# Two graph attention layers on eight cores: attention vectors loaded as one row and spread on the chip, score columns as VectorE products, new order

**Profile.** How to read it: one execution, slowest core, us unless ns; L and a number is a source line. 1 busy time by engine, 2 the same in 40 slices (tenths; PEclk the granted TensorE clock), 3 DMA queues, 4 the chain that set the end, 5 groups by cost and what they waited for, 6 DMA issues and landing times.

```text
span 105.4 us, 2056 instructions; the slowest of 8 cores (104.8 to 105.4 us)
## 1 busy us (share of the span) xinstructions
PE 94.9 (90%) x604; PEld 82.8 (79%) x604; DVE 64.3 (61%) x250; ACT 77.4 (73%) x208; POOL 44.3 (42%) x88
## 2 busy tenths in 40 slices
PE   4999799999699999999999999999999999999700
PEld 4997568986597987876899899999989999976500
DVE  0000342969798748947559867956429755967870
ACT  3200288985939999999999999999999977567000
POOL 4000000174064028067758995394072990034570
PEclk9999999999999999999999999999999999999995
DMA  0799998999400000000000000000000002002022
GB/s 5 207 233 273 294 309 220 310 320 281 146 3 3 0 6 0 0 0 0 3 0 0 6 3 0 0 0 3 6 0 0 0 0 100 6 0 82 21 100 100
DMA packets 8541, 8.01 MB, mean 76 GB/s; under 512 B 593, under 2 KB 8273, under 8 KB 8530
## 3 DMA queue, kind: packets, MB, share of 16 engines
q1 hardware_dynamic: 8384, 7.87, 25.5%
q10 hardware_dynamic: 146, 0.01, 0.1%
HBM read 6.83 MB, written 1.05 MB: 75 GB/s over the span
## 4 chain that ended last, share of the span: by engine, by line
PE 71%; ACT 11%; DVE 9%; issue 4%; POOL 1%; POOLq 1%; DVEq 0%; ACTq 0%
PE PS L1046 13%; PE PS L1036 11%; PE PS L983 9%; PE PS L996 8%; PE PS L960 7%; PE PS L1018 6%; PE PS L1008 4%; PE PS L969 4%; PE PS L1025 3%; ACT PS L380 3%; ACT probB L399 3%; PE PS L935 2%; PE PS L953 2%; PE PS L1055 1%; DVE y L657 1%
## 5 line engine op out<-in xcount | busy, mean ns | idle before, releaser
L290 POOL TENSOR_SCALAR probB<-probB,rdenB 128x256 f32<-128x256 f32 x32 | 14.9, 483 | 13.4 <-DVE rdenB L651 13.3
L399 ACT ACTIVATE probB<-probB,aminB 128x256 f32<-128x256 f32 x32 | 16.1, 541 | 0.0
L1046 PE MATMUL PS<-probTB,VB 128*128 128x256 f32 x64 | 15.9, 381 | 0.0
L380 ACT ACTIVATE PS<-PS,VB 128x256 f32<-128x256 f32 x32 | 12.9, 465 | 0.0
L624 DVE CUSTOM_DVE_ANT_0 probB<-PS,gate_bc 128x256 f32<-128x256 f32 x32 | 12.1, 419 | 0.9 <-ACT PS L380 0.9
L1046 PEld LDWEIGHTS PS<-probTB,VB 128*128 128x128 f32 x64 | 11.3, 190 | 1.1
L257 POOL TENSOR_SCALAR_AFFINE_SELECT gate_bc<-gate_bc 128x128 bf16<-128x128 bf16 x8 | 2.2, 308 | 20.8 <-DVE gate_bc L618 20.8
L983 PE MATMUL PS<-WhB,inhB 128*128 128x260 f32 x32 | 9.7, 302 | 1.1 <-DVE inlB L679 1.0
L373 ACT ACTIVATE VA<-PS 128x258 f32<-128x258 f32 x8 | 3.1, 387 | 10.1 <-PE PS L969 9.8
L996 PE MATMUL PS<-WhC,inhC 128*128 128x258 f32 x32 | 10.3, 321 | 0.0
L412 ACT ACTIVATE probTB<-PS 128x512 f32<-128x512 f32 x16 | 9.3, 611 | 0.6 <-PE PS L1018 0.6
(11 more groups left out here) (105 smaller groups left out, 239.2 us busy)
## 6 DMA issues: line engine op xcount, KB each, us to landing
xTin<-x_t SPq DMA_DIRECT2D x4, 256.0 KB, 6.4
adj_in<-adj SPq DMA_DIRECT2D x4, 256.0 KB, 6.7
xres<-x SPq DMA_DIRECT2D x4, 256.0 KB, 8.1
adjT_in<-adj_t SPq DMA_DIRECT2D x4, 256.0 KB, 8.4
out<-y SPq DMA_DIRECT2D x3, 256.0 KB, 2.1
WTB<-L_gnn_W_t SPq DMA_DIRECT2D x1, 512.0 KB, 9.4
WB<-L_gnn_W SPq DMA_DIRECT2D x2, 256.0 KB, 8.2
WTC<-L_gnn_W_t SPq DMA_DIRECT2D x1, 512.0 KB, 9.1
```

Of the source, the lines that this page charges most:

```text
L290: last = pool.tensor_scalar(p, p, B.rden[t.at][:, k, h:h + 1], 1.0, ALU.mult, ALU.mult)
L380: return nc.scalar.activation(PS[b][:, o:o + N], PS[b][:, 0:N], ACT.Prelu, bias=L.V[t.slot][:, k, h, 1:2], alpha=SLOPE)
L399: last = nc.scalar.activation(p, p, ACT.Exp, bias=B.amin[t.at][:, k, h:h + 1], scale=-1.0, accum_out=den[t.at][:, k, h:h + 1])
L1046: last = nc.tensor.matmul(PS[b][:, o:o + N], B.V[t.slot][:, k, h, 2:B.F + 2], B.probT[h][t.slot][:, k, :], start=(k == 0), stop=(k == NT - 1))
```

**Old kernel.**

| | before |
|---|---|
| time, median of 3 runs | 107.68 us (107.68 to 107.89) |
| time of the profiled execution | 107.11 us |
| its span on the slowest core | 105.4 us |
| TensorE busy | 94.9 us (90%) |
| VectorE busy | 64.3 us (61%) |
| ScalarE busy | 77.4 us (73%) |
| GpSimd busy | 44.3 us (42%) |
| DMA moved | 8.01 MB |
| share of TensorE in the chain that ended last | 71% |
| one VectorE scalar_tensor_tensor of 128x256 (L657) | 0.42 us |
| two spread transposes of 128x128 in layer A (L1008) at 13.13 us, in the chain | 0.42 us |
| end of TensorE's last matmul | 99.40 us |

**Reference program.**

```python
def gat_layer(x, mask, W, a_src, a_dst, bias, concat):
    xl = (x @ W).reshape(B, N, H, F)
    asrc = jnp.einsum('bnhf,hf->bnh', xl, a_src)
    adst = jnp.einsum('bnhf,hf->bnh', xl, a_dst)
    e = leaky_relu(asrc[:, :, None, :] + adst[:, None, :, :], 0.2)
    attn = softmax(where(mask[..., None], e, NEG_INF), axis=1)
    out = jnp.einsum('bsdh,bshf->bdhf', attn, xl)
    return (concat or mean over heads of out) + bias

# A: one head, softmax over neighbours, elu, no bias
x = layernorm(x + elu(attention(x @ W0, a) @ (x @ W0)))
# B: 4 heads of 128, concatenated, bias b1, elu; C: one head of 256, bias b2
h = elu(gat_layer(x, mask, W1, att_src1, att_dst1, b1, True))
x = layernorm(x + gat_layer(h, mask, W2, att_src2, att_dst2, b2, False))
```

**Change tried.** The three transposed weights (1.25 MB) and the 128 x 16 tile of vectors are no longer loaded. All vectors and biases come as one row on one partition. A matmul with a single contraction row (K=1) spreads 512 of its elements to all partitions in a PSUM bank; it is done for A, for B twice, for C and for b1. ScalarE copies the spread vectors of B and C to SBUF, and A's are read from PSUM. VectorE makes each score column as an element-wise product of the weights with a spread vector, with the sum accumulated into the column: 4 products of 128x256 for A, 16 of 128x128 for B and 8 of 128x256 for C. For the negated column sums of W2, GpSimd first adds its four tiles into one, so that one matmul is left of four. The 20 opening matmuls are gone and 7 stand in the middle of the list. `y2` shares the memory of `y0`. The order of the calls and the PSUM banks are new on every compute engine. Of the diff, the lists of calls are cut to their beginnings and to the two places that hold new work.

```diff
-        vec = sb("vec", [P, 16])
-        row = sb("row", [1, HD + D])
+
+        ROW = {"A": 0, "B0": 2 * D, "B1": 2 * D + HD, "C": 2 * D + 2 * HD, "b1": 4 * D + 2 * HD, "b2": 4 * D + 3 * HD}
+        row = sb("row", [1, 5 * D + 3 * HD])
+        B.att = sb("attB", [P, 2, HD])
+        C.att = sb("attC", [P, 2, D])
         b1x = sb("b1x", [P, B.H, B.F + 2])
         b2x = sb("b2x", [P, D + 2])
-        A.WT = sb("WTA", [P, 2, A.KT * P])
-        B.WT = sb("WTB", [P, 4, B.KT * P])
-        C.WT = sb("WTC", [P, 2, C.KT * P])
+        WS = sb("WS", [P, 3, D + 2])
+        for L in LAYERS:
+            L.prod = sb("prod" + L.name, [P, 2, L.F])
...
-        y2 = slots("y2", [P, NT, D], count=NB)
+
+        y2 = y0
...
-            load_turned_weights(A)
             load_weights(A)
             load_xT(t0)
             load_adj(t0)
             load_residual(t0)
             load_xT(t1)
             load_adj(t1)
-            load_turned_weights(B)
...
-            load_turned_weights(C)
...
+            def sum_weights():
+                pool.wait_ge(C.s_wld, DMA)
+                pool.wait_ge(s_wab, C.cols)
+                pool.tensor_tensor(WS[:, 0:2, :], C.W[:, 0:2, 0, :], C.W[:, 2:4, 0, :], ALU.add).then_inc(s_wsum2, 1)
+                pool.wait_ge(s_wsum2, 1)
+                pool.tensor_tensor(WS[:, 2, :], WS[:, 0, :], WS[:, 1, :], ALU.add).then_inc(s_wsum2, 1)
...
-                act.dma_start(vec[:, :], vectors).then_inc(s_small, DMA)
                 act.dma_start(row[:, :], rows).then_inc(s_small, DMA)
...
+            def copy_vectors(n, b):
+                act.wait_ge(s_att[n], 1)
+                to = C.att[:, :, :] if n == "C" else B.att[:, int(n[1]), :]
+                v = PS[b][:, :].rearrange("p (j f) -> p j f", j=2) if n == "C" else PS[b][:, :]
+                nc.scalar.activation(to, v, ACT.Copy).then_inc(s_attc[n], 1)
...
-            def score_columns(L, b):
-                dve.wait_ge(s_wsum, L.nth)
-                nc.vector.tensor_copy(L.W[:, :, :, 0:2],
-                                      PS[b][:, 0:L.KT * L.H * 2].rearrange("p (k h j) -> p k h j", k=L.KT, h=L.H))\
-                    .then_inc(s_wab, 1)
-
+            def score_columns(L, k, heads, done, b=0):
+
+                dve.wait_ge(L.s_wld, (B.KT if L is B else 1) * DMA)
+                for n in {"A": ("A",), "B": ("B0", "B1"), "C": ("C",)}[L.name]:
+                    dve.wait_ge(s_att[n] if L is A else s_attc[n], 1)
+                for h in heads:
+                    for j in range(2):
+                        if L is A:
+                            v = PS[b][:, j * D:(j + 1) * D]
+                        else:
+                            v = L.att[:, j, h * L.F:(h + 1) * L.F]
+                        if done > 1:
+                            dve.wait_ge(s_wab, done - 1)
+                        nc.vector.scalar_tensor_tensor(out=L.prod[:, j, :], in0=L.W[:, k, h, 2:L.F + 2], scalar=1.0, in1=v,
+                                                       op0=ALU.mult, op1=ALU.mult, accum_out=L.W[:, k, h, j:j + 1])\
+                            .then_inc(s_wab, 1)
+                        done += 1
...
-            score_columns(A, 0)
-            finish_b1(1)
+            score_columns(A, 0, (0,), 1, 0)
+            score_columns(A, 1, (0,), 3, 0)
             make_gate_a(t0)
+            make_gate_a(t1)
             least_row(A, 1, 2, t0)
             least_row(A, 0, 2, t0)
-            make_gate_a(t1)
-            inverse_sum(A, 1, 2, t0)
-            least_row(A, 0, 1, t1)
-            inverse_sum(A, 0, 0, t0)
-            least_row(A, 1, 1, t1)
-            residual_exp(1, 2, t0)
-            residual_sum(1, 2, t0)
+            score_columns(B, 0, (0, 1), 5)
+            score_columns(B, 0, (2, 3), 9)
+            inverse_sum(A, 1, 6, t0)
+            least_row(A, 0, 3, t1)
+            score_columns(B, 1, (0, 1), 13)
+            inverse_sum(A, 0, 4, t0)
+            least_row(A, 1, 3, t1)
+            score_columns(B, 1, (2, 3), 17)
...
-            def score_sums(L, b):
-
-                take_bank(b, [s_wab], L.nth)
-                pe.wait_ge(s_small, 2 * DMA)
-                pe.wait_ge(L.s_wtld, DMA)
-                first = {"A": 0, "B": 4, "C": 12}[L.name]
-                for k in range(L.KT):
-                    for h in range(L.H):
-                        parts = (h,) if L is B else range(2)
-                        o = (k * L.H + h) * 2
-                        for f in parts:
-                            last = nc.tensor.matmul(PS[b][:, o:o + 2], L.WT[:, f, k * P:(k + 1) * P],
-                                                    vec[:, first + 2 * f:first + 2 * f + 2],
-                                                    start=(f == parts[0]), stop=(f == parts[-1]))
-                last.then_inc(s_wsum, 1)
-
-            def bias_rows(b):
-                take_bank(b, [s_b1x], 2)
-                pe.wait_ge(s_small, 2 * DMA)
-                nc.tensor.matmul(PS[b][:, 0:HD], ones[0:1, :], row[:, 0:HD], start=True, stop=True).then_inc(s_b1r, 1)
+            def spread_vectors(n, b):
+
+                if n == "b1":
+                    take_bank(b, [s_b1x], 2)
+                elif n == "A":
+                    take_bank(b, [s_wab], A.cols)
+                else:
+                    take_bank(b, [s_attc[n]], 1)
+                pe.wait_ge(s_small, DMA)
+                nc.tensor.matmul(PS[b][:, 0:BANK], ones[0:1, :], row[:, ROW[n]:ROW[n] + BANK], start=True, stop=True)\
+                    .then_inc(s_b1r if n == "b1" else s_att[n], 1)
 
             def column_sums(b):
                 take_bank(b, [s_b2x], 1)
-                pe.wait_ge(s_small, 2 * DMA)
-                pe.wait_ge(C.s_wld, DMA)
-                pe.wait_ge(s_wab, C.nth)
-                for k in range(C.KT):
-                    if k == 1:
-                        nc.tensor.matmul(PS[b][:, 2:D + 2], ones[0:1, :], row[:, HD:HD + D], start=False, stop=False)
-                    last = nc.tensor.matmul(PS[b][:, 0:D + 2], minus[:, :], C.W[:, k, 0, :], start=(k == 0),
-                                            stop=(k == C.KT - 1))
-                last.then_inc(s_cs, 1)
-
+                pe.wait_ge(s_small, DMA)
+                pe.wait_ge(s_wsum2, 2)
+                nc.tensor.matmul(PS[b][:, 0:D + 2], minus[:, :], WS[:, 2, :], start=True, stop=False)
+                nc.tensor.matmul(PS[b][:, 2:D + 2], ones[0:1, :], row[:, ROW["b2"]:ROW["b2"] + D], start=False, stop=True)\
+                    .then_inc(s_cs, 1)
...
-            warm_up(0, 20)
-            score_sums(A, 0)
-            bias_rows(1)
+            spread_vectors("A", 0)
+            spread_vectors("B0", 6)
+            spread_vectors("B1", 3)
             project_a(1, 0, t0)
-            project_a(0, 2, t0)
+            project_a(0, 4, t0)
+            spread_vectors("C", 1)
             spread(A, 0, 2, t0)
-            project_a(0, 0, t1)
-            project_a(1, 1, t1)
-            transpose_row(A, 1, 2, t0)
-            spread(A, 0, 1, t1)
-            transpose_row(A, 0, 0, t0)
-            weigh(A, 1, 2, t0)
-            weigh(A, 0, 0, t0)
-            score_sums(B, 3)
+            project_a(1, 7, t1)
+            project_a(0, 5, t1)
+            transpose_row(A, 1, 0, t0)
...
+            spread(B, 0, 4, t1)
+            spread(B, 1, 6, t1)
+            warm_up(5, 7)
+            transpose_x1(5, t2)
+            transpose_weights(3, 1, t0)
...
+            project(1, 0, 0, t3)
+            project(0, 1, 7, t3)
+            column_sums(2)
+            project_half(0, 0, True, 4, t0)
+            project_half(1, 0, True, 5, t0)
...
```

More of the change, by code:

```diff
@@ L41, in __init__, with gat_kernel @@
         self.before = at - SLOTS + 1
-def gat_kernel(nc, x, xT, adj, adjT, w0, w0T, w1, w1T, w2, w2T, vectors, rows, out):
+def gat_kernel(nc, x, xT, adj, adjT, w0, w1, w2, rows, out):
     NB, N, D = x.shape
@@ L482, in _ @@
[L482 to L487, removed]
+            copy_row(A, 1, 0, t0)
+            leaky_both(A, 3, t1)
+            copy_row(A, 0, 4, t0)
+            copy_vectors("C", 1)
+            elu_exp_first(1, 6, t0)
+            exp_row(A, 0, t1)
+            relu_first(1, 6, t0)
+            elu_exp_first(0, 4, t0)
+            exp_row(A, 1, t1)
@@ L492, in _ @@
-            leaky(2, 0, t0)
+            copy_row(A, 0, 2, t2)
+            values(A, 1, 0, 1, t3)
+            values(A, 0, 0, 5, t3)
+            copy_row(A, 1, 3, t2)
+            high_b(4, t0)
+            leaky_both(A, 3, t3)
+            elu_exp_first(0, 0, t2)
+            elu_exp_first(1, 2, t2)
+            exp_row(A, 1, t3)
+            relu_first(0, 0, t2)
+            relu_first(1, 2, t2)
+            exp_row(A, 0, t3)
+            copy_row(A, 1, 3, t3)
+            leaky(2, 5, t0)
@@ L501, in _ @@
+            leaky(1, 6, t1)
+            leaky(0, 4, t1)
             exp(1, t0)
[L502 to L514, removed]
+            high_b(5, t2)
@@ L535, in _ @@
[L535 to L538, removed]
```

(253 more changed lines are left out.)

482 lines of the change are left out of this document (138 added, 344 removed).

**Effect.**

| | before | after |
|---|---|---|
| time, median | 107.68 us (4 runs) | 109.78 us (4 runs, 109.47 to 110.18) |
| time of the profiled execution | 107.11 us | 109.80 us |
| spans of the eight cores in it | 104.8 to 105.4 us | 104.7 to 107.4 us |
| TensorE busy | 94.9 us | 95.2 us on core 0, 92.5 us on core 3 |
| VectorE busy | 64.3 us | 73.3 us |

The account below looks back on a forecast made before the run. TensorE bounds the kernel, busy 94.9 us of a 105.4 us span. A 2.1 us earlier start plus 1.2 us less work gives 3.3 us, less 0.2 us for new gaps: 104.6 us, range 102.9 to 107.2.

Parts of the forecast that it names:

- The first projection: TensorE's opening: three single-row spreads end near 8.2 us, so the projection starts near 8.3 us, 2.1 us earlier.
- The sum: Whole kernel: 2.1 us earlier start plus 1.2 us less TensorE work is 3.3 us, minus 0.2 us for new gaps.
- the slow rate for the spreads: TensorE's opening runs slower, so about 1.7 us a spread, 5 us for the three ahead of the first projection.
- 1.2 us less work: TensorE after the opening: 4.8 us out; spreads of C and b1, 2.1 us, and seven constant matmuls, 1.5 us, in.
- New gaps: Allowance of 0.2 us taken off the 3.3 us gain.
- The strongest way to slower: VectorE's added products, some 10 us, delay layer A; TensorE waits about 4 us more, 10 to 40 us: 108.4 us; slower 0.17.

**Why the prediction was wrong.**

The forecast was 104.6 us, faster with a chance of 0.77; measured was 109.78 us against 107.68 us, slower.

The main cause: the attention vectors are spread by matmuls with a single contraction row, and behind these TensorE is at its lower clock. Two runs show it. The kernel before with its 20 opening matmuls cut to one row, equal in number, columns and density, took 114.87 us against 107.54 us: TensorE was busy on them for 8.9 us without a gap and the level did not rise. And the changed kernel with the same columns spread over 128 rows, as four matmuls of 128 columns for each one of 512, took 105.24 us, 4.5 us less, although its opening began 1.3 us later. These 4.5 us are not the opening alone: 0.6 us lies outside the cores' spans, and a later stretch of 3.4 us at the lower clock, near 30 us, was there on two cores instead of seven. The Trainium skill, "TensorE: Matmul & The Clock Gate", Part 1, says that the throttled clock is the default and that activity releases it. The trace of the kernel before agrees: in its run of full-height constant matmuls the records begun in half a microsecond rise from four to seven near 6.5 us.

Point by point. "Slow core" means core 0 of the profiled execution after the change (span 107.4 us), "fast core" its core 3 (104.8 us).

- The first projection was to start near 8.3 us, 2.1 us earlier than before: right. It starts at 8.42 us on the fast core and at 8.68 us on the slow one; the three spreads ahead of it took 5.45 us, 1.8 us each, where 1.7 was estimated.
- The sum then let all that stands behind the first projection run at its old speed: this is the step that failed. From the first projection to the last matmul the kernel before took 88.95 us, and the forecast made that about 1.0 us less. It became 90.45 us on the fast core and 93.21 us on the slow one. The first four projection matmuls took 3.6 to 3.8 us instead of 2.0, the next four 1.9 us on the fast core and 3.4 us on the slow one. At the first weighing of values the fast core stands at 16.44 us, the kernel before at 16.52 us, and the slow core at 19.50 us. The rows of the kernel before held the hint: its constant matmuls took 0.36 us each where the same shape takes 0.21 us later, so the full speed was reached inside their run, and the change takes that run away. I used the slow rate for the spreads and dropped it right behind them.
- The time is that of the slowest of eight cores. By the durations the full clock comes at 12 to 13 us on four cores and, as an estimate from how long the second set of projections took, at 17 to 18 us on the four others. The mean of the eight spans rose by 0.7 us (105.1 to 105.8), the longest by 2.0 us (105.4 to 107.4), so a mean over cores would have hidden most of the loss.
- TensorE was to have 1.2 us less work: the removed work did go (no score sums, one column-sum matmul with the weights instead of four), but TensorE was busy for 95.2 us on the slow core against 94.9 us before, since the same columns took longer; on the fast core it was 92.5 us. With full-height spreads and the collision below mended, the kernel took 103.86 us, 3.7 us under the kernel before (107.51 us, measured beside it). So the change can pay, and by about the forecast size (3.1 us), but that agreement is luck in its parts. On the slowest core of that kernel the first projection starts at 10.09 us, only 0.4 us earlier than before where 2.1 was forecast, and the stretch from there to the last matmul takes 86.25 us, 2.7 us less where 1.0 was forecast.
- New gaps were priced at 0.2 us: mis-sized. The new order on GpSimd puts the split of W1 (2.55 us) beside VectorE's first normalisation, where one instruction grew from 0.41 to 2.46 us, and TensorE waited 2.1 us for it. With those two calls swapped back the changed kernel took 107.93 us, 1.85 us less; with full-height spreads the same swap gave 1.4 us (105.24 to 103.86). The Trainium skill, "SBUF — State Buffer", SBUF: two separate sides, says that VectorE and GpSimd share one port pair, and that where VectorE's instruction needs it, one of the two holds the pair for its whole instruction while the other waits. The trace agrees: the 2.46 us instruction ended within 0.2 us of the split, and after the swap another VectorE instruction took 1.61 us instead of 0.41.
- Part of that 1.85 us may be a second loss of clock: behind the wait seven of the eight cores ran 3.4 us at the lower level. With products of 2 elements instead of 128 that stretch vanished though the collision stayed, so it is marginal and moves with small shifts. Its price can be estimated in the kernel with full-height spreads: the two cores that had it took 103.1 and 103.6 us, three whose first weighing started within 0.7 us of theirs 101.5 to 101.7 us.
- The strongest way to slower was named as VectorE's products. They came 0.33 us apart, near the 0.3 us estimated, and 16 made 5.3 us, but with them cut short the first normalisation began only 0.7 us earlier. That kernel took 108.05 us, 1.73 us less than the changed one, with the later stretch gone too; how much of this is the products' own is not shown. With the products in full and the two other causes mended the kernel took 103.86 us, so they do not make it slower by themselves; the direction was slower for another reason.

What stays open: about 0.7 us of the loss lies outside the cores' spans. The profiled time exceeded the longest span by 1.7 us before and by 2.4 us after (2.4 to 2.9 in four executions). With full-height spreads it was 1.8 us, with 14 opening matmuls put back 1.7 us, with only the calls on GpSimd swapped 1.9 to 2.9 us. No run shows what makes it. Open too is why the clock comes late on some cores and not on others, and whether it is the height alone that loses a clock already full, as the single-row spreads are also longer (512 columns) than the full-height matmuls that took their place.

**What to carry to other kernels.**

Before opening work that looks idle is taken out, ask which clock the work behind it will get, and whether what replaces it is full-height; behind matmuls over one contraction row, TensorE ran at half speed here for 3 to 10 us. With several cores, read their spans first: where they spread more than before (2.7 us against 0.6 to 2.0 us here), look whether each core gets its clock at its own moment. When an order changes on GpSimd, check which VectorE instructions now run beside its longest one.

**What the runs showed of the hardware that was not expected.**

- Single-row matmuls did not raise the clock: 20 of them made 8.9 us without a gap, at 0.44 us each to the last. They also stood ahead of the loss of a clock that was already full: with 14 opening matmuls put back, the granted clock fell to 0.50 on six of eight cores in or right behind three spreads of 2.8 to 3.4 us in all, on two of them while TensorE had not been idle since 1.49 us. Even spaced by full-height work of about 1 us they left core 0 at a granted clock of 0.57 between 16 and 20 us, while the seven other cores kept it.
- The granted clock reads 1.00 from the start of the span, while durations show the lower level: 3.81 us for four projection matmuls that take 1.9 us later.
- More opening matmuls were no cure: 14 of them ahead of the spreads gave 111.1 us against 109.78 us.
